# Two transformer layers with experts: router biases, expert casts, the first two expert steps and idle matmuls rearranged

### What does this kernel compute?

```python
# layer 0: x (8, 256, 128)
Q, K = l2norm(x @ W_q.T), l2norm(x @ W_k.T);  V = x @ W_v.T
x1 = layernorm(x + Q * mean(K * V, over tokens))
h  = gelu(layernorm(x1 @ Wr1 + br1, eps=1e-6) * ln_scale + ln_bias)   # 64 wide
p  = softmax(h @ Wr2 + br2)                       # 8 experts, the best 2 kept and rescaled
for e in range(8):
    a, b = split(x1 @ W1[e] + b1[e])              # 128 -> 2 x 512
    out += ((a * gelu(b)) @ W2[e] + b2[e]) * mask[e]
x2 = layernorm(x1 + out)
# layer 1: grouped convolutions, 4 rounds of linear attention, a gelu MLP, a ternary gated FFN
```

### Which lines change?

Five parts. The casts of expert e + 2 move on ScalarE from chunks 0 and 1 of expert e to chunks 2 and 3. The router's first bias is added by VectorE, and its second is one more row of the logits' product, against a row of ones in `hT`. The split of expert 0's low parts on VectorE comes after the x1 tiles, and its second half after the low parts of x1. The products of steps 0 and 1 are issued together, the high ones first. The idle matmuls become 7 for 6 at the start, 2 of 32 columns for 1 of 128 before the mean, and none between the two transposes of x1. The mean and variance buffers change their layout, so that the powers on GpSimd read adjacent numbers.

```diff
@@ norm_parts, norm_apply, norm_power
-                nc.vector.bn_aggr(mv[:, t, :], st[eps][:, t, :])
+                nc.vector.bn_aggr(mv[:, :, t], st[eps][:, t, :])
-                nc.gpsimd.tensor_tensor(rs[:, t:t + n], mv[:, t:t + n, 1], minus_half[:, 0:n], ALU.pow)
+                nc.gpsimd.tensor_tensor(rs[:, t:t + n], mv[:, 1, t:t + n], minus_half[:, 0:n], ALU.pow)
@@ TensorE
-            stay_warm(up_bank[1], 6)
+            stay_warm(up_bank[1], 7)
...
-            stay_warm(up_bank[1], 1)
+            stay_warm(up_bank[1], 2, P // 4)
...
-            turn(pe, mix_pe, x1_t, x1_bank, mix_vec, warm=up_bank[1])
+            turn(pe, mix_pe, x1_t, x1_bank, mix_vec)
@@ route_h
-                for t in range(T):
-                    nc.tensor.matmul(route_bank[:, t * R:(t + 1) * R], ones[0:1, :], router[0:1, ROUTER["br1"]],
-                                     start=(t == 0), stop=False)
@@ route_logits
-                for t in range(T):
-                    nc.tensor.matmul(route_bank[:, t * E:(t + 1) * E], ones[0:1, :], router[0:1, ROUTER["br2"]],
-                                     start=(t == 0), stop=False)
-                for t in range(T):
-                    mm = nc.tensor.matmul(route_bank[:, t * E:(t + 1) * E], hT[:, tile(t)], router[0:R, ROUTER["wr2"]],
-                                          start=False, stop=(t == T - 1))
+                pe.wait_ge(one_row, 1)
+                for t in range(T):
+                    mm = nc.tensor.matmul(route_bank[:, t * E:(t + 1) * E], hT[:, tile(t)], router[0:R + 1, ROUTER["wr2"]],
+                                          start=(t == 0), stop=(t == T - 1))
@@ steps 0 and 1
+            def first_two():
+
+                hi, lo = w1hi[:, 0], w1lo[:, 0]
+                gates = [(gate_bank[s][:, 0:N], gate_at(s)) for s in range(2)]
+                ups = [(up_bank[s][:, 0:N], up_at(s)) for s in range(2)]
+                pe.wait_ge(w1_hi, 2)
+                for dst, at in gates + ups:
+                    nc.tensor.matmul(dst, hi[:, at], x1hi[:], start=True, stop=False)
+                pe.wait_ge(first_lo, 1)
+                for dst, at in gates:
+                    nc.tensor.matmul(dst, lo[:, at], x1hi[:], start=False, stop=False)
+                pe.wait_ge(mix_vec.sem, mix_vec.after("x1lo", T - 1))
+                for dst, at in gates:
+                    lo_product(dst, hi[:, at], x1lo[:], True).then_inc(moe_gate, 1)
+                for dst, at in ups:
+                    lo_product(dst, hi[:, at], x1lo[:], False)
+                pe.wait_ge(first_lo, 2)
+                for dst, at in ups:
+                    nc.tensor.matmul(dst, lo[:, at], x1hi[:], start=False, stop=True).then_inc(moe_up, 1)
...
-            aside = {1: route_h, 8: route_turn, 11: route_logits, 19: route_weights, 21: route_bias}
+            aside = {8: route_turn, 11: route_logits, 19: route_weights, 21: route_bias}
             pe.wait_ge(mix_act.sem, mix_act.after("x1hi", T - 1))
-            for s in range(STEPS):
+            first_two()
+            route_h()
+            for s in range(2, STEPS):
@@ ScalarE, in the loop over the steps
-                if e + 2 < E and j < 2:
-                    split_w1(e + 2, j)
+                if e + 2 < E and j >= 2:
+                    split_w1(e + 2, j - 2)
@@ VectorE, before the experts
+            for t in range(T):
+                norm_apply(dve, m, sums, x1_t, mix_pool, t)
             split_first(0)
-            for t in range(T):
-                norm_apply(dve, m, sums, x1_t, mix_pool, t)
-            split_first(1)
             for t in range(T):
                 dve.wait_ge(mix_act.sem, mix_act.after("x1hi", t))
                 nc.vector.tensor_tensor(x1lo[:, tile(t)], x1_bank[t][:, tile(t)], x1hi[:, tile(t)].bitcast(F32),
                                         ALU.subtract).then_inc(m.sem, 1)
+            split_first(1)
@@ VectorE, route_hidden
+                nc.vector.tensor_tensor(hn[:], route_bank[:, 0:T * R].rearrange("p (t r) -> p t r", t=T),
+                                        router[:, ROUTER["br1"]].unsqueeze(1).to_broadcast([P, T, R]), ALU.add)
+                after("hidden")
                 for t in range(T):
-                    nc.vector.bn_stats(rst[:, t, 0:6], hidden[t]).then_inc(route_vec.sem, 1)
-                after("stats", T - 1)
-                dve.wait_ge(set_pool.sem, set_pool.after("eps4"))
-                nc.vector.scalar_tensor_tensor(out=rst[:, :, 8], in0=rst[:, :, 2], scalar=1e-6 * R, in1=rst[:, :, 5], ...)
-                nc.vector.tensor_scalar(rst[:, :, 2:6:3], rst[:, :, 2:6:3], 0.0, None, ALU.mult).then_inc(route_vec.sem, 1)
+                    nc.vector.bn_stats(rst[:, t, 0:6], hn[:, t, :]).then_inc(route_vec.sem, 1)
```

More of the change, by code:

```diff
@@ L64 @@
 SECOND = Cols(("wq", D), ("x_t", T * D), ("ident", P))
-ROUTER = Cols(("wr1", R), ("br1", R), ("r_g", 1), ("r_b", 1), ("wr2", E), ("br2", E), ("number", E),
+ROUTER = Cols(("wr1", R), ("br1", R), ("r_g", 1), ("r_b", 1), ("wr2", E), ("number", E),
               ("e_b1", 2 * FC * E), ("e_b2", D))
@@ L166, in build @@
         st = {eps: sb(f"st{n}", [P, T, 9]) for n, eps in enumerate((1e-5, 1e-12))}
-        mv = sb("mv", [P, T, 2])
+        mv = sb("mv", [P, 2, T])
         rs = sb("rs", [P, T])
@@ L185, in build @@
         hn = sb("hn", [P, T, R])
-        rstat = (sb("rst", [P, T, 9]), sb("rmv", [P, T, 2]), sb("rrs", [P, T]))
-        hT = sb("hT", [R, N])
+        rstat = (sb("rst", [P, T, 9]), sb("rmv", [P, 2, T]), sb("rrs", [P, T]))
+        hT = sb("hT", [R + 1, N])
         best = sb("best", [P, T, E])
@@ L261, in build @@
         w3_scaled = sem("w3_scaled")
-        set_pool = Steps(sem("set_pool"), *[(name, 1) for name in ("mean_of", "half", "eps4", "eps0", "eps1", "eps2", "eps3", "ones", "pads", "x2pad", "warm",
+        set_pool = Steps(sem("set_pool"), *[(name, 1) for name in ("mean_of", "half", "eps0", "eps1", "eps2", "eps3", "eps4", "eps5", "ones", "pads", "x2pad", "warm",
                                                                    "offset", "centred")])
@@ L272, in build @@
         mix_pool = Steps(sem("mix_pool"), ("rk", 1), ("rq", 1), ("rstd", 1))
-        w1_hi, w1_lo, first_lo = sem("w1_hi"), sem("w1_lo"), sem("first_lo")
+        w1_hi, w1_lo, first_lo, one_row = sem("w1_hi"), sem("w1_lo"), sem("first_lo"), sem("one_row")
         route_pe = Steps(sem("route_pe"), ("h", 1), ("hT", 1), ("logit", 1), ("wT", 1), ("b2", 1))
         route_act = Steps(sem("route_act"), ("gelu", 1), ("lead", 1), ("wT", 1))
-        route_vec = Steps(sem("route_vec"), ("stats", T), ("spread", 1), ("cleared", 1), ("aggr", T), ("norm", T), ("best", T), ("which", T),
+        route_vec = Steps(sem("route_vec"), ("hidden", 1), ("stats", T), ("aggr", T), ("norm", T), ("best", T), ("which", T),
                           ("less", 1), ("whichf", 1), ("first", T), ("apart", T), ("both", T), ("twice", T), ("weight", 1),
@@ L331, in aggr @@
                 dve.wait_ge(set_pool.sem, set_pool.after("eps3"))
-                nc.vector.bn_aggr(mv[:, t, :], st[eps][:, t, :]).then_inc(steps.sem, 1)
+                nc.vector.bn_aggr(mv[:, :, t], st[eps][:, t, :]).then_inc(steps.sem, 1)
             return {tag + "stats": stats, tag + "aggr": aggr}
@@ L338, in norm_apply @@
             dve.wait_ge(power.sem, power.after(tag + "rstd", min(t, power.count[tag + "rstd"] - 1)))
-            nc.vector.tensor_scalar(dst[:, t, :], src[t], mv[:, t, 0:1], rs[:, t:t + 1], ALU.subtract, ALU.mult).then_inc(steps.sem, 1)
+            nc.vector.tensor_scalar(dst[:, t, :], src[t], mv[:, 0, t:t + 1], rs[:, t:t + 1], ALU.subtract, ALU.mult).then_inc(steps.sem, 1)
         def normalise(dve, steps, src, dst, eps, power, before=(), ready=None, then=None, order=abreast):
@@ L355, in norm_power @@
                 pool.wait_ge(vec.sem, vec.after(f"{tag}aggr{t + n - 1}"))
-                nc.gpsimd.tensor_tensor(rs[:, t:t + n], mv[:, t:t + n, 1], minus_half[:, 0:n], ALU.pow).then_inc(steps.sem, 1)
+                nc.gpsimd.tensor_tensor(rs[:, t:t + n], mv[:, 1, t:t + n], minus_half[:, 0:n], ALU.pow).then_inc(steps.sem, 1)
         def turn(pe, steps, src, dst, vec, name="apply", warm=None):
@@ L373, in lo_product, with stay_warm @@
             return nc.tensor.matmul(dst, whi, xlo, start=False, stop=stop)
-        def stay_warm(dst, n):
+        def stay_warm(dst, n, width=P):
             for _ in range(n):
-                nc.tensor.matmul(dst[:, 0:P], mean_of[:], mean_of[:], start=True, stop=True)
+                nc.tensor.matmul(dst[:, 0:width], mean_of[:], mean_of[:, 0:width], start=True, stop=True)
         k0_bank, v0_bank, q0_bank, mean_bank, x1_bank = bank[0:2], bank[2:4], bank[4:6], bank[6], [bank[3], bank[2]]
@@ L475, in route_h @@
                 pe.wait_ge(router_got, 16)
-                pe.wait_ge(set_pool.sem, set_pool.after("ones"))
                 pe.wait_ge(mix_act.sem, mix_act.after("x1F", T - 1))
                 for t in range(T):
```

(62 more changed lines are left out.)

### What does the profiler show before the change?

One profiled execution on the slowest core, in us unless ns is written; L12 is line 12 of the kernel. 1 busy time (PEld: TensorE's weight loads), 2 busy tenths in 40 slices (PEclk: granted clock), 3 DMA queues, 4 the chain that ended last, 5 costly groups with the idle time before them and its releaser, 6 DMA issues.

```text
span 126.7 us, 2587 instructions; the slowest of 8 cores (125.6 to 126.7 us)
## 1 busy us (share of the span) xinstructions
PE 119.0 (94%) x892; PEld 111.3 (88%) x892; DVE 89.0 (70%) x294; ACT 75.6 (60%) x189; POOL 42.5 (34%) x68
## 2 busy tenths in 40 slices
PE   6899999999999999999998999999999997999980
PEld 6798899999999999978896878889798996999970
DVE  0068366343999989965777989999998987886022
ACT  4351956656567369668791867778592922873220
POOL 6043549953673400023754424050323051000011
PEclk9999999999999999999999999999999999999998
DMA  4999994734499997000000000000000000000001
GB/s 67 223 316 305 369 311 170 244 83 175 138 301 272 334 327 290 0 0 3 5 3 0 0 0 3 0 5 0 3 0 0 5 0 0 0 0 5 0 0 41
DMA packets 2463, 12.66 MB, mean 100 GB/s; under 512 B 273, under 2 KB 657, under 8 KB 2194
## 3 DMA queue, kind: packets, MB, share of 16 engines
q1 hardware_dynamic: 2450, 12.49, 31.8%
HBM read 12.36 MB, written 0.13 MB: 99 GB/s over the span
## 4 chain that ended last, share of the span: by engine, by line
PE 85%; DVE 4%; DMA 3%; issue 2%; ACT 2%; POOL 1%; POOLq 0%
PE bank L469 11%; PE bank L368 11%; PE bank L373 10%; PE bank L369 10%; PE bank L378 5%; PE bank L597 4%; PE bank L628 3%; DMA first<-in_first 3%; PE bank L604 3%; PE bank L572 3%; PE bank L362 2%; PE bank L653 2%; PE bank L681 2%; PE bank L687 1%; PE bank L654 1%
## 5 line engine op out<-in xcount | busy, mean ns | idle before, releaser
L356 POOL TENSOR_TENSOR rs<-mv,minus_half 128x1 f32<-128x1 f32 (+1 forms) x18 | 10.7, 603 | 55.3 <-DVE mv L332 55.3
L810 ACT ACTIVATE g<-bank,router 128x256 f32<-128x256 f32 x32 | 15.1, 473 | 13.9 <-PE bank L373 13.9
L1103 DVE SCALAR_TENSOR_TENSOR p<-bank,router,g 128x256 f32<-128x256 f32 x32 | 15.3, 478 | 11.0 <-ACT g L810 9.4
L1325 POOL TENSOR_TENSOR w1lo<-expert,w1hi 128x512 fp32r<-128x512 f32 x14 | 17.7, 1286 | 10.5 <-ACT w1hi L756 10.4
L368 PE MATMUL bank<-x1hi,w1hi 128*128 128x256 f32 x64 | 20.8, 324 | 0.4 <-ACT x1hi L762 0.4
L469 PE MATMUL bank<-expert,p 128*128 128x128 f32 x128 | 19.5, 277 | 0.0
L373 PE MATMUL bank<-x1lo,w1hi 128*128 128x256 f32 x64 | 18.3, 285 | 0.0
L369 PE MATMUL bank<-x1hi,w1lo 128*128 128x256 f32 x64 | 18.2, 284 | 0.0
L469 PEld LDWEIGHTS bank<-expert,p 128*128 128x128 f32 x128 | 17.0, 191 | 0.2
L378 PE MATMUL bank<-mean_of 128*128 128x128 f32 x98 | 15.6, 305 | 1.0 <-POOL rst L1305 1.0
L378 PEld LDWEIGHTS bank<-mean_of 128*128 128x128 f32 x98 | 14.4, 223 | 1.0 <-POOL rst L1305 1.0
(11 more groups left out here) (209 smaller groups left out, 283.8 us busy)
## 6 DMA issues: line engine op xcount, KB each, us to landing
expert<-in_expert SPq DMA_DIRECT2D x7, 768.0 KB, 9.2
tern<-in_tern SPq DMA_DIRECT2D x1, 2816.0 KB, 20.2
att_w<-in_att_w SPq DMA_DIRECT2D x1, 1536.0 KB, 10.7
late<-in_late SPq DMA_DIRECT2D x1, 887.5 KB, 16.0
expert<-in_expert SPq DMA_DIRECT2D x1, 512.0 KB, 6.1
first<-in_first SPq DMA_DIRECT2D x1, 256.0 KB, 3.7
second<-in_second SPq DMA_DIRECT2D x1, 256.0 KB, 4.0
expert<-in_expert SPq DMA_DIRECT2D x1, 256.0 KB, 7.1
```

The lines of the kernel that those rows point to most:

```text
L356: nc.gpsimd.tensor_tensor(rs[:, t:t + n], mv[:, t:t + n, 1], minus_half[:, 0:n], ALU.pow).then_inc(steps.sem, 1)
L810: nc.scalar.activation(g[:, s % 2, :], gate_bank[s % 2][:, 0:N], ACT.Gelu_apprx_tanh, bias=router[:, at:at + 1]).then_inc(moe_gelu, 1)
L1103: nc.vector.scalar_tensor_tensor(out=p[:, e % 2, j, :], in0=up_bank[s % 2][:, 0:N], scalar=router[:, at:at + 1], in1=g[:, s % 2, :], op0=A ...
L1325: nc.gpsimd.tensor_tensor(w1lo[:, e % W1SETS, half], expert[:, e % SLOTS, EXPERT["w1"]][:, half], w1hi[:, e % W1SETS, half].bitcast(F32), ...
```

### How fast was the old version?

| | before |
|---|---|
| time, median of 3 | 128.78 us (128.23 to 141.55) |
| the profiled execution | 128.48 us, span 126.7 us |
| spans of the 8 cores | 125.6 to 126.7 us, granted clock 0.993 to 1.0 |
| busy: PE, weight load, DVE, ACT, POOL | 119.0, 111.3, 89.0, 75.6, 42.5 us |
| chain that ended last | PE 85%, DVE 4%, DMA 3%, issue 2%, ACT 2%, POOL 1% |

### What did the forecast say?

TensorE was taken to set the time from the first expert step to the experts' end. Savings of 0.54 + 0.45 + 0.15 + 0.1 + 0.1 + 0.1 = 1.4 us gave 127.4 us, range 126.3 to 128.4.

### Faster or slower?

New time over old: 0.9886, so faster.

The kernel after takes 127.07 us (median, 126.59 to 129.69) where the kernel before takes 128.43; the ratio is 0.9886 with a 95% interval of 0.9858 to 0.9914. The profiled execution took 126.74 us with a span of 125.0 us, and its cores span 123.8 to 125.0.

A forecast was written before the change was run, and what follows sets the result against it.

The forecast's parts named there:

- TensorE is full behind the start: From the first expert step to the experts' end, TensorE is busy 9 tenths or more, so only TensorE work removed counts.
- The second bias: Router's second bias product on TensorE, in the full stretch: taking it off is worth all of its 0.54 us.
- The first bias: Router's first bias product, before step 2: 0.58 us off TensorE, counted as 0.45 because step 0's gelu must be awaited.
- high parts first: Start of the experts: issuing the high products first hides the splits and saves perhaps 0.1 us.
- The power on GpSimd: Reciprocal root ahead of x1: 1.04 us beside a VectorE split, estimated 0.7 alone; some 0.15 of the 0.35 counts.
- the idle passes: 24 idle TensorE passes until 12.00 us, ahead of x1's transposes: they let only some 0.15 of GpSimd's 0.35 us through.
- The idle pair between the transposes: Idle matmuls between the two transposes of x1, ahead of the experts: removing them gives 0.1 us.
- the smaller one before the mean: Idle matmuls ahead of the mean's product, made smaller: gives 0.1 us.
- Casts moved on ScalarE: Casts within the expert steps: moving them buys nothing, since ScalarE has 0.61 cast and 0.48 gelu per 1.17 us step.
- The slow side: Clock drops to 1.2 GHz at the first experts, doubling 2.7 us of TensorE; with a second such stretch, 132.8 us.

### Why the size was right and several of its terms were not

The kernel became 1.1% faster (ratio 0.9886, 0.9858 to 0.9914; 128.43 to 127.07 us). The main cause is TensorE work taken off the full stretch of the experts together with an earlier start of the experts, and the moved casts are what lets the start through. In the traces (medians over the cores) 0.82 us comes at the router's logits, 0.83 us is there by the fourth second-layer product (of it 0.53 already at the first expert matmul), and 0.17 us comes at step 22. With only the casts put back, all was lost: in one run the median core spanned 126.2 us, as before, against 124.2.

The forecast was 127.4 us, a gain of 1.4 us. Term by term:

- **TensorE is full behind the start, so matmuls taken off there count in full.** Right. Steps are 1.15 to 1.17 us apart in both kernels but for the router's insertions and step 22, and the gain made by the last expert product (1.85 us) stays to the end (1.84).
- **The second bias, 0.54 us.** Right in mechanism, too small: it gave 0.82. The term counted the four passes of the bias. But the product behind it went from 64 rows of weights to 65, and that alone is 0.29 us: with 64 rows and no bias the steps were 1.89 us apart, with 65 rows 1.60, and with the bias back on TensorE 2.42.
- **The first bias 0.45, and high parts first 0.1, in the start.** Near, where expert 1's weights landed in time; too large on the median core. On cores whose cast of expert 1 did not wait for its landing, the way from the first expert matmul to the fourth second-layer product took 7.05 us in the kernel before (without its three cores that lost time to a late landing), 6.96 with both biases put back and 6.60 after. So the bias gives 0.36 there and the order of steps 0 and 1 gives 0.09. But in the kernel after, step 2 began 1.56 to 1.58 us after ScalarE began to cast expert 1, on all eight cores, since it waits for the gelu of step 0 behind that cast; and on six of them the cast waited for the landing. The wait is 0.9 us on the slowest core, and on the median core 0.30 of the 0.45 is left.
- **The power on GpSimd, 0.35 us shorter, of which 0.15 gets past the idle passes.** The cause was right: with the VectorE split back beside it, the power took 1.03 us again and 0.69 without, on every core. The step that failed is the idle passes: the whole 0.3 got through. In the kernel before the transposes of x1 began 0.40 us after the x1 tiles did, on all eight cores, so it is the tiles that they waited for. On seven cores the idle passes ended 0.5 to 0.6 us earlier than the transposes began. On the eighth, the core that the page of before shows, the passes ran until 12.00, behind the latest first load of all (4.4 us), and there too the transposes kept their 0.40 us (the tiles begin at 11.52); only on that core would they have held earlier tiles back:

```profile
11.92 0.33 PE L362 MATMUL bank<-second,x_t 128*128 128x128 f32 x1
```

- **The idle pair between the transposes, and the smaller one before the mean, 0.1 each.** From the first transpose to the first expert matmul it takes 0.94 us instead of 1.02, on every core. The end of the mean's product comes 0.1 us earlier on the median core, but that is far below the scatter of the first load's landing (3.5 to 4.4 us before), so it isn't shown.
- **"Casts moved on ScalarE buy nothing where TensorE is already full."** This step failed. Putting only the casts back cost the median core 2.0 us in one run (1.7 against the runs of the kernel after), and moving only the casts in the kernel before gained 0.5 us on cores 0 to 3. The full share of TensorE hid two waits. First, ScalarE works in order: in the old place the cast of expert 2 stands between the gelus of steps 0 and 1 and waits until the weights land, up to 1.42 us in one run. Then the second product of the second layer started at 17.2 to 17.3 us whether step 2 began at 13.8 or at 14.7; in the kernel after it starts at 16.2. Second, the new place of the first bias made the router's norm an operation from SBUF to SBUF. Beside four GpSimd splits in a row, which the old casts release at that time, its two instructions took 2.6 us instead of 0.59, and step 8 came 0.8 us late. Reading the bank instead, with the casts still in the old place, they took 0.59 and the wait was gone.
- **The slow side, a clock that falls with fewer idle matmuls.** It didn't come: the granted clock is at its full level, 2.4 GHz, in every slice after, and before in every slice but the last (8 tenths).

That the sum was right is luck. Against the traces it was 0.28 too small for the second bias, 0.18 too small ahead of the first expert matmul (0.35 for 0.53) and 0.17 too small for the casts at step 22, which it put at nothing; and 0.25 too large between the first expert matmul and the fourth second-layer product (0.55 for 0.30 on the median core). The misses cancel only in part: the traces gain 1.84 us, and the measured time 1.36. The profiled run of the kernel after was a short one, its median core at 124.2 us against 124.5 over the runs. Part of what the start gained now ends at the landing of expert 1 on some cores (13.2 us on the slowest core of after). How much of the rest is that, and how much the scatter of the kernel before (128.43 us in one set of runs, 128.66 in another), stays open.

### What carries over to other kernels?

An instruction on an engine that is busy for only 60% of the span can still bound the busiest one: ask for each instruction moved what it waits for (a load landing), what stands behind it in the same queue, and what it releases at that moment on GpSimd. When small products stand within a full stretch of TensorE, take the price from the distance of the large ones around them, not from their own rows. And read the start over all cores: one core's trace showed idle passes running up to the transposes, and on the other seven they had ended 0.5 us before. To price a part of the start, compare the cores on which no landing was late: 7.05, 6.96 and 6.60 us above, where the medians over all cores (7.12, 7.13, 6.82) hide the smaller of the two terms.

### What did the runs show of the hardware?

- Four fp32 passes with 64 rows of weights made the steps around them 0.29 us longer than the same passes with 65 rows (1.89 against 1.60 us).
- Two VectorE operations of 128x64 fp32 from SBUF to SBUF took 2.6 us on all eight cores beside GpSimd's subtractions back to back (5.0 us for four), 0.73 us where they met only the end of a pair of them, and 0.59 us from a bank beside the same four.
- It goes the other way too: GpSimd's power took 1.03 us instead of 0.69 when a VectorE subtraction with two SBUF inputs had started just before it.
